# Mixing stage: transposes and gate logits in one product of 160 columns, keys and values in two row tiles, Gram product with one column of ones

**Profile.** One profiled execution on the slowest core, in us unless ns is written; L12 is line 12 of the kernel. 1 busy time (PEld: TensorE's weight loads), 2 busy tenths in 40 slices (PEclk: granted clock), 3 DMA queues, 4 the chain that ended last, 5 costly groups with the idle time before them and its releaser, 6 DMA issues. The chain is left out here.

```text
span 2016.9 us, 42253 instructions
## 1 busy us (share of the span) xinstructions
PE 1680.1 (83%) x12394; PEld 1007.3 (50%) x12395; DVE 1493.2 (74%) x4270; ACT 1120.3 (56%) x1836; POOL 1061.1 (53%) x1228
## 2 busy tenths in 40 slices
PE   4888748899899899899578988888872899999997
PEld 2555522222222222222156766666751778888886
DVE  5999937989888998898537777767772556666664
ACT  2888845556556555655366666656651344444443
POOL 0000036656656656655003666656666477777776
PEclk9888879999999999999789999999985999999999
DMA  7555711322222322221200000000001322222221
GB/s 166 133 130 128 216 42 42 126 85 97 111 83 83 125 83 97 111 83 43 42 1 5 30 28 30 27 25 29 28 31 35 65 65 61 67 70 71 68 61 31
DMA packets 117622, 143.92 MB, mean 71 GB/s; under 512 B 16462, under 2 KB 103361, under 8 KB 113296
## 3 DMA queue, kind: packets, MB, share of 16 engines
q1 hardware_dynamic: 101136, 123.34, 21.6%
q0 software_dynamic: 16384, 19.37, 3.0%
HBM read 101.69 MB, written 45.09 MB: 73 GB/s over the span
## 5 line engine op out<-in xcount | busy, mean ns | idle before, releaser
L1784 POOL DMA_INDIRECT out_h<-y,x_rows x320 | 315.0, 984 | 140.7 <-issue 93.3
L1013 POOL TENSOR_TENSOR tree<-xs 128x1024 f32<-128x1024 f32 x64 | 155.4, 2428 | 255.0 <-POOLq L75 252.5
L1729 ACT ACTIVATE act<-p_h 128x512 f32<-128x512 f32 x160 | 95.6, 597 | 249.9 <-PE p_h L1687 249.9
L1529 POOL DMA_INDIRECT pages<-rows,place_i x192 | 194.9, 1015 | 67.6 <-issue 67.3
L1761 DVE SCALAR_TENSOR_TENSOR hid<-p_h,x_rows,act 128x128 f32<-128x128 f32 x640 | 180.2, 344 | 37.2 <-ACT act L1729 31.9
L1711 PE MATMUL p_y<-w,hid_t 128*128 x1280 | 177.0, 279 | 20.8 <-issue 19.4
L741 PE MATMUL p_kv<-xs,wk 64*64 64x512 f32 x1024 | 153.0, 668 | 48.4 <-DVE qk L952 48.3
L937 DVE TENSOR_TENSOR w_wide<-p_kv,w_wide 128x1024 f32<-128x1024 f32 x128 | 155.8, 1221 | 37.5 <-ACT w_wide L866 25.6
L1687 PE MATMUL p_h<-w,xt 128*128 x1280 | 169.9, 274 | 12.5 <-DVE hid L1761 9.4
L952 DVE TENSOR_TENSOR qk<-p_kv,qs 128x1024 f32<-128x1024 f32 x128 | 153.3, 1217 | 34.4 <-PE p_kv L741 34.4
L1711 PEld LDWEIGHTS p_y<-w,hid_t 128*128 128x128 f32 x1280 | 155.5, 190 | 38.9 <-issue 38.6
(11 more groups left out here) (288 smaller groups left out, 4079.7 us busy)
## 6 DMA issues: line engine op xcount, KB each, us to landing
xs<-in_x SPq DMA_DIRECT2D x32, 2048.0 KB, 8.1
pages<-pad SPq DMA_DIRECT2D x16, 1320.0 KB, 9.2
x_rows<-pages SPq DMA_DIRECT2D x160, 132.0 KB
out_h<-y,x_rows POOLq DMA_INDIRECT x320, 2.1
ids<-in_ids SPq DMA_DIRECT2D x16, 256.0 KB, 5.4
pos<-in_pos SPq DMA_DIRECT2D x16, 256.0 KB, 3.4
pages<-rows,place_i POOLq DMA_INDIRECT x192, 2.3
raw<-in_w SPq DMA_DIRECT2D x4, 512.0 KB, 8.3
```

Of the source, the lines that this page charges most:

```text
L1013: G.tensor_tensor(tree1[:, :].rearrange("p (y rowx) -> p y rowx", rowx=128), halves[:, rows, 0, :], halves[:, rows, 1, :], ALU.add).then_i ...
L1529: G.indirect_dma_start(out=n.pages, out_offset=bass.IndirectOffsetOnAxis(ap=place_i[:, (u - 8) % 4, r:r + 1], axis=0), in_=rows[:, (u - 8) ...
L1784: nc.gpsimd.indirect_dma_start(out=out_rows, out_offset=bass.IndirectOffsetOnAxis(ap=rows[:, uo, j, ROW_NO:ROW_NO + 1], axis=0), in_=y[:, ...
```

**Old kernel.**

| what | value |
|---|---|
| time, median of 3 | 2021.02 us (2018.97 to 2022.57) |
| profiled execution | 2019.63 us, its span 2016.9 us |
| TensorE matmul busy over the span | 1680.1 us, 83% |
| VectorE busy | 1493.2 us, 74% |
| ScalarE busy | 1120.3 us, 56% |
| mixing stage, 1200 to 1250 us: TensorE | 45.07 of 50 us, granted clock 1.00 |
| mixing stage, 1200 to 1250 us: VectorE, ScalarE | 39.62 and 32.75 of 50 us |

**Computes.**

```python
qkv = jnp.einsum('bnc,oc->bno', x, W_qkv) + b_qkv
qkv = qkv.reshape(B, HW, HEADS, 3 * HEADC).transpose(0, 2, 1, 3)
q, k, v = jnp.split(qkv, 3, axis=-1)
k = _layernorm(k, kln_w, kln_b)
v = _layernorm(v, vln_w, vln_b)
kv = jnp.einsum('bhnd,bhne->bhde', k, v) / HW
out = jnp.einsum('bhnd,bhde->bhne', q, kv)
...
return jax.nn.gelu(proj, approximate=False) + bias
...
logits = jnp.einsum('bsd,de->bse', x, gate_w) + gate_b
```

**Modification.** Three products of the mixing stage are rewritten, and one is moved in TensorE's order.

- The gate logits and the transposes of `xn2` become one product for each tile of tokens, with 128 columns of identity and 32 of gate weights on the right; the bias of the logits follows in one product for all three tiles. The logits now stand in `p_cent2`, next to the transposed values.
- Keys and values are formed per sample: the bias first, 384 columns for each sample and bank, then for each tile of tokens and sample a product over 64 rows in a row tile of its own, 128 columns.
- The Gram product has keys and one column of ones on the right (129 columns) in place of keys and a copy of the key bias (256 columns); VectorE multiplies the column out with a prepared factor, in a second instruction.
- As `p_cent2` now holds the logits, `d_cent` waits for `e_at`, and it stands behind the Gram product.

```diff
+        mask_w = ctx.enter_context(nc.sbuf_tensor("mask_w", [P, P], FP32))
...
-                nc.vector.tensor_tensor(n.kv_fix[:, 0, :], n.kv_fix[:, 1, :], k_w, ALU.mult)
+                nc.vector.tensor_tensor(n.kv_fix[:, 0, :], mask_w[:, :], k_w, ALU.mult)
+                nc.vector.tensor_tensor(n.kv_fix[:, 1, :], mask_w[:, :], k_b, ALU.mult)
...
-        kv_n = sb("kv_n", [P, T3, 3, P])
+        V_AT = P + 4
+        kv_n = sb("kv_n", [P, T3, 2 * V_AT])
...
+        turn_and_gate = n.w[:, W_AT["turn"][0]:W_AT["gate"][1]]
+        X_W = P + 2 * E_N
+        logits_of = lambda r: p_cent2[:, X_W * (r // 2) + P + E_N * (r % 2):X_W * (r // 2) + P + E_N * (r % 2) + E_N]
+        turned_x = p_cent2[:, 0:T3 * X_W].rearrange("p (t w) -> p t w", t=T3)[:, :, 0:P]
...
             @block.tensor
...
-                    if on[4]:
-                        pe.wait_ge(s["c_added"], d + 1)
-                        wait(pe, s["d_lo"], d)
-                        mm(p_cent2[:, 0:TOK], K("center"), mixed[:, (u - 4) % 2, :], start=True, stop=True).then_inc(s["d_cent"], 1)
                     if on[6]:
...
                         for t in range(T3):
-                            mm(p_first[:, 0:2 * P], kv_n[:, t, 2, :], kv_n[:, t, 0:2, :], start=(t == 0), stop=(t == T3 - 1), skip_group_check=True)
-                            last = mm(p_first[:, 2 * P:3 * P], W("kv_ln_b")[:, P:2 * P], kv_n[:, t, 0, :], start=False, stop=(t == T3 - 1), skip_group_check=True)
+                            mm(p_first[:, 0:P + 1], kv_n[:, t, V_AT:V_AT + P], kv_n[:, t, 0:P + 1], start=(t == 0), stop=(t == T3 - 1), skip_group_check=True)
+                            last = mm(p_first[:, 2 * P:3 * P], W("kv_ln_b")[:, P:2 * P], kv_n[:, t, 0:P], start=False, stop=(t == T3 - 1), skip_group_check=True)
                         last.then_inc(s["c_m"], 1)
+                    if on[4]:
+                        pe.wait_ge(s["c_added"], d + 1)
+                        wait(pe, s["d_lo"], d)
+                        read("e_at", e + 1)
+                        mm(p_cent2[:, 0:TOK], K("center"), mixed[:, (u - 4) % 2, :], start=True, stop=True).then_inc(s["d_cent"], 1)
                     if on[0]:
                         pe.wait_ge(s["a_sq"], a + 1)
...
                         for t in range(T3):
-                            out = p_second[:, 32 * t:32 * t + 32]
-                            mm(out, xn2[:, t:TOK:T3], W("gate"), start=True, stop=False)
-                            last = mm(out, H16("ones16"), n.bias_parts[:, 4 * C:4 * C + 32], start=False, stop=True)
-                        last.then_inc(s["d_logits"], 1)
-                        for t in range(T3):
-                            last = turn(p_cent2[:, P * t:P * t + P], xn2[:, t:TOK:T3], K("ident"))
-                        last.then_inc(s["d_xt"], 1)
+                            mm(p_cent2[:, X_W * t:X_W * t + X_W], xn2[:, t:TOK:T3], turn_and_gate, start=(t == 0), stop=(t == T3 - 1), skip_group_check=True)
+                        mm(p_cent2[:, 0:T3 * X_W].rearrange("p (t w) -> p t w", t=T3)[:, :, P:X_W], H16("ones16"),
+                           n.bias_parts[:, 4 * C:4 * C + 32].unsqueeze(1).broadcast_to([P, T3, 32]), start=False, stop=True,
+                           skip_group_check=True).then_inc(s["d_logits"], 1)
...
                         wait(pe, s["b_n"], a)
+                        for smp in range(2):
+                            mm(p_kv[smp][:, 0:T3 * P], H16("ones16"),
+                               n.bias_parts[:, 0:4 * C].rearrange("p (a s c) -> p a s c", a=2, s=2)[:, :, smp, :].unsqueeze(1).broadcast_to([P, T3, 2, C]),
+                               start=True, stop=True)
+                        pe.sem_inc(s["b_go"], 1)
                         for t in range(T3):
-                            out = (p_kv0 if t < 2 else p_kv1)[:, 256 * (t % 2):256 * (t % 2) + 256]
-                            mm(out, xn[:, u % 4, P * t:P * t + P], n.mkv[:, :, :, :].rearrange("p a b c -> p (a b c)"),
-                               start=True, stop=False)
-                            last = mm(out, H16("ones16"), n.bias_parts[:, 0:4 * C], start=False, stop=True)
+                            for smp in range(2):
+                                half = slice(C * smp, C * smp + C)
+                                last = mm(p_kv[smp][:, P * t:P * t + P], xn[half, u % 4, P * t:P * t + P], n.mkv[half, :, smp, :],
+                                          start=False, stop=True, tile_position=(C * smp, 0), skip_group_check=True)
                         last.then_inc(s["b_kv"], 1)
...
             @block.scalar
...
-                        A(kv_sq[:, 0:2, :], p_kv0[:, :].rearrange("p (t c) -> p t c", t=2), ACT.Square)
-                        A(kv_sq[:, 2, :], p_kv1[:, 0:4 * C], ACT.Square).then_inc(s["b_sq"], 1)
+                        for smp in range(2):
+                            last = A(kv_sq[:, smp, :, :].rearrange("p t c -> p (t c)"), p_kv[smp][:, 0:TOK], ACT.Square)
+                        last.then_inc(s["b_sq"], 1)
...
             @block.vector
...
-                            last = V.max_index(best_at[:, r, :], best[:, r, :], p_second[:, E_N * r:E_N * r + E_N])
+                            last = V.max_index(best_at[:, r, :], best[:, r, :], logits_of(r))
...
-                        V.tensor_tensor(kv_w[:, :, :], p_first[:, 0:3 * P].rearrange("p (k e) -> p k e", k=3), n.kv_fix[:, :, :], ALU.mult).then_inc(s["c_w"], 1)
+                        V.tensor_tensor(kv_w[:, 0:3:2, :], p_first[:, :].rearrange("p (k e) -> p k e", k=2)[:, :, 0:P], n.kv_fix[:, 0:3:2, :], ALU.mult)
+                        V.tensor_tensor(kv_w[:, 1, :], p_first[:, P:P + 1].broadcast_to([P, P]), n.kv_fix[:, 1, :], ALU.mult).then_inc(s["c_w"], 1)
```

More of the change, by code:

```diff
@@ L158 @@
            ("mproj", 128), ("mproj_b", 1), ("kv_ln_w", 256), ("kv_ln_b", 256),
-           ("gate", 32), ("gate_b", 32), ("w3", E_N * C),
+           ("turn", 128), ("gate", 32), ("gate_b", 32), ("w3", E_N * C),
            ("c1", 4 * 128), ("c1_b", 1), ("c2", 5 * 64), ("c2_b", 1), ("c3", 3 * 2), ("c3_b", 1),
@@ L204, in pack_weights @@
         put(name, np.concatenate([np.tile(g[k].reshape(C), 2), np.tile(g[v].reshape(C), 2)])[None, :])
+    put("turn", np.eye(P))
     both("gate", g["L0_ffn_gate_w"])
@@ L308, in _ @@
                 k_w, k_b = W("kv_ln_w")[:, 0:P], W("kv_ln_b")[:, 0:P]
-                nc.vector.tensor_scalar(n.kv_fix[:, 1, :], K("mask4"), W("mv_ln_w"), None, ALU.mult).then_inc(split, 1)
+                nc.vector.tensor_scalar(mask_w[:, :], K("mask4"), W("mv_ln_w"), None, ALU.mult).then_inc(split, 1)
                 nc.vector.tensor_tensor(n.kv_fix[:, 2, :], K("mask4"), k_w, ALU.mult)
@@ L1061, in mixing @@
         p_cent, p_cent2, p_kv0, p_kv1, p_first, p_second, p_third, p_fourth = bank
+        p_kv = (p_kv0, p_kv1)
         T3 = TOK // P
@@ L1071, in mixing @@
         xn2 = sb("xn2", [P, TOK])
-        kv_sq = sb("kv_sq", [P, T3, 4 * C])
+        kv_sq = sb("kv_sq", [P, 2, T3, 2 * C])
         kv_ss, kv_log, kv_std, kv_eased, kv_inv = (sb(x, [P, T3 * C]) for x in ("kv_ss", "kv_log", "kv_std", "kv_eased", "kv_inv"))
-        kv_n = sb("kv_n", [P, T3, 3, P])
+        V_AT = P + 4
+        kv_n = sb("kv_n", [P, T3, 2 * V_AT])
         kv_w = sb("kv_w", [P, 3, P])
@@ L1107, in mixing @@
         names = ("a_cent a_sq a_var a_log a_rstd a_xn a_added b_kv b_sq b_ss b_log b_std b_eased b_inv b_n bk_set "
-                 "c_m c_w c_g c_gcopy c_h c_bias c_hcopy c_proj c_gelu c_added d_cent d_sq d_var d_log d_rstd d_xn d_logits d_ht d_xt "
+                 "c_m c_w c_g c_gcopy c_h c_bias c_hcopy c_proj c_gelu c_added d_cent d_sq d_var d_log d_rstd d_xn d_logits d_ht "
                  "d_hcopy d_hi d_lo e_go e_top e_at e_gap e_order e_twice e_duo e_same e_hot e_same_before e_before e_code "
@@ L1111, in mixing @@
                  "f_wrapped f_end f_edge f_edge1 f_edge2 f_limit f_state "
-                 "g_new g_front g_wide g_moved g_address g_ahead g_place f_go h_go")
+                 "b_go g_new g_front g_wide g_moved g_address g_ahead g_place f_go h_go")
         s = {name: n.sem("m_" + name) for name in names.split()}
@@ L1116, in mixing @@
         K = lambda name: n.f[:, F32_AT[name][0]:F32_AT[name][1]]
+        turn_and_gate = n.w[:, W_AT["turn"][0]:W_AT["gate"][1]]
+        X_W = P + 2 * E_N
+        logits_of = lambda r: p_cent2[:, X_W * (r // 2) + P + E_N * (r % 2):X_W * (r // 2) + P + E_N * (r % 2) + E_N]
+        turned_x = p_cent2[:, 0:T3 * X_W].rearrange("p (t w) -> p t w", t=T3)[:, :, 0:P]
+        by_tile = lambda t: t.rearrange("p (t s) c -> p t s c", t=T3)
         H16 = lambda name: n.h[:, F16_AT[name][0]:F16_AT[name][1]]
@@ L1169, in body @@
                            start=True, stop=True).then_inc(s["g_new"], 1)
-                    if on[4]:
-                        pe.wait_ge(s["c_added"], d + 1)
-                        wait(pe, s["d_lo"], d)
```

(39 more changed lines are left out.)

**After the run.** Slower: a run takes 1.4% more time than it did.

The changed kernel takes 2049.61 us, the median of four runs (2045.51 to 2055.49), against 2020.8 us before. The ratio is 1.0145, with a 95% interval of 1.0117 to 1.0172: about 29 us slower. The profiled execution took 2045.51 us, its span 2043.7 us. Over that span TensorE is busy for 1661.6 us, 18.5 us less than before: there is less work, and it takes longer.

A forecast was written before the change was run, and what follows sets the result against it. The prediction took the mixing step as bound by a chain of TensorE and ScalarE taking turns; 1.34 - 0.54 - 0.35 = +0.45 us for each of about 32 steps, +14 us, gave 2035 us, range 2016 to 2050.

The forecast's parts named there:

- What bounds the stage: Mixing stage, 14.8 us a step: a chain in which TensorE and ScalarE take turns waiting, with room on VectorE.
- The late square and table load, +1.34 us: Mixing step: logarithm 4.23 us after the Gram product's start instead of 2.89, 1.34 us later, Gram saving included.
- Gate and transposes, -0.54 us: Mixing step: 480 columns at the Gram product's price, with bias and page product, take about 1.1 us instead of 1.64.
- Keys and values, -0.35 us: Mixing step, 1.71 us before: saves nothing if weight loads set the pace, about 0.68 if row tiles overlap; 0.35 taken.
- The sum for a step, +0.45 us: Each mixing step: 1.34 - 0.54 - 0.35 = +0.45 us.
- from +0.45 us for a step to +14 us for the kernel: Whole kernel: +0.45 us for each of about 32 mixing steps makes +14 us.
- The way to the other side, 1971 us if the late load were absorbed: Mixing step 1.57 us shorter if TensorE's work alone set the pace, about 1971 us; faster by over 0.2%: chance 0.2.

**Why the prediction was right in its direction and too low in its size.**

The changed kernel is 29 us slower because one product was moved: the centering product, which reads `mixed`, stands behind the Gram product, which puts a square and a table load of 1.28 us into the chain to the logarithm, and the longer wait for that logarithm lets TensorE's clock fall in about every second step. With this product alone put back the kernel takes 1973.07 us instead of 2049.61. The chain was in the prediction; the clock was not.

**What bounds the stage: right.** A step was read as a chain in which TensorE and ScalarE take turns. TensorE has less work after the change (1661.6 us busy, 1680.1 before), and the kernel is slower by 29 us.

**The late square and table load, +1.34 us: right, and the main cause.** ScalarE runs, in the order of its instructions, the square of that product, then a table load of 1.28 us, then the logarithm on which all the rest of the step hangs. Before, square and load ran while TensorE did the Gram product; now they begin when it has ended, as they need the product behind it. The logarithm starts 4.17 us after the Gram product's start instead of 2.89, 1.28 us later; the way from square to logarithm takes 1.91 us, 0.11 less than was taken for it. With the centering product put back into its old place and all else of the change kept, the kernel takes 1973.07 us, 2.5% less than before the change instead of 1.45% more. With the load alone moved ahead of that square it takes 1992.91 us. With the move alone, without the rewritten products, it takes 2142.95 us, and in its steps at full clock the logarithm starts 1.91 us later and the step is 1.89 us longer.

**Gate and transposes, -0.54 us: the right sign, mis-sized.** One run added ten spare products in TensorE's wait for the logarithm to the changed kernel, which kept the clock at 1.00 (called the filled run below). In it gate and transposes take 1.36 us where they took 1.64: 0.28 less, about half of what was forecast. The price per column was taken from the Gram product, 1.77 ns; 480 columns would be 0.85 us by it. The six passes took 1.16. Their weights are columns taken with a stride of three, and one load of them lasts 0.26 us in the mean, against 0.19 for the Gram product's; that the stride is the reason was not tested alone.

**Keys and values, -0.35 us: about right.** This was put halfway between no gain and two row tiles fully side by side (0.68). The stretch takes 1.28 us instead of 1.71, 0.43 less. Six products of two passes and 128 columns would be 1.36 us in series at 1.77 ns for a column; they take 0.86. So the two row tiles seem to overlap, but not by a full factor of two. The Trainium skill, "TensorEngine Tiling (Array Packing)", Key Properties, says that tiles load weights and multiply independently of each other, and that a change of the tiling mode drains the engine. The shorter time agrees with the first; a gap of 0.32 us stands on the weight queue ahead of these loads, and no run here separates a drain from it.

**The sum for a step, +0.45 us: right at full clock.** A step of the filled run has +1.29 us (Gram product to logarithm), -0.28 (gate and transposes), -0.43 (keys and values) and -0.08 (from the projection to the Gram product), which is +0.50. The time of that run is only 0.34% above the kernel before, 7 us, and its mean step is only 0.31 us longer (468.7 us over 31 steps, against 459.2). In the trace of the kernel before two steps, from 1325.6 us, took 18.81 and 17.45 us instead of 14.83, 6.6 us in all: in the first TensorE waited 4.11 us for VectorE, which itself sat idle for 4.92 us with no releaser in the profile, and the clock was at 0.50 for about the first 6 us of the second. Such a stall stands in the trace with the centering product put back too (TensorE waited 2.65 us for VectorE at 1321 us), and not in that of the changed kernel; its cause is open.

**The step that failed: from +0.45 us for a step to +14 us for the kernel.** The prediction multiplied by 32 and took it that every product would run at the speed it had before, so TensorE's clock stood in the sum at nothing. The runs put it at about 22 us. The longer wait for the logarithm leaves TensorE with little to do, and then its clock falls. Windows of 1 us of the changed kernel (window, length, busy time of TensorE, its weight loads, VectorE, ScalarE, GpSimd, granted clock, DMA share, GB/s):

```profile
1202.00:1203.00 1.00, 0.77 (x2) 0.15 (x2) 0.96 (x5) 0.23 (x2) 0.96 (x1) 1.00 0.00 0
1203.00:1204.00 1.00, 0.51 (x2) 0.54 (x3) 0.83 (x7) 1.00 (x3) 0.88 (x1) 0.74 0.00 0
1204.00:1205.00 1.00, 1.00 (x7) 1.00 (x6) 0.82 (x4) 0.40 (x2) 0.69 (x2) 0.50 0.19 68
1205.00:1206.00 1.00, 1.00 (x7) 0.87 (x6) 1.00 (x11) 0.28 (x1) 0.69 (x2) 0.50 0.01 0
1206.00:1207.00 1.00, 1.00 (x7) 1.00 (x6) 0.96 (x3) 0.00 (x0) 0.98 (x2) 0.55 0.20 68
1207.00:1208.00 1.00, 1.00 (x8) 1.00 (x7) 0.00 (x0) 0.77 (x3) 0.02 (x1) 1.00 0.20 68
```

And its timeline in the same stretch:

```profile
1200.79 0.49 PE L1215 MATMUL mix<-hot,h 128*128 128x120 f16 x6 [1.34 <-ACT log L1309]
...
1203.49 1.62 PE L1229 MATMUL mix<-w,kv_w 128*128 128x128 f32 x6 [0.72 <-issue]
...
1204.90 0.64 PE L1230 MATMUL mix<-w,kv_const 128*128 128x128 f32 x2
...
1205.97 0.73 PE L1241 MATMUL mix<-g_t,w 128*128 128x128 f32 x2
...
1207.05 1.31 PE L1247 MATMUL mix<-w,xn 128*128 128x160 f32 x6
```

TensorE had waited 1.34 us ahead of the product at 1200.79 us (line 1215) and was busy for 0.21, 0.66, 0.77 and 0.51 us in the four windows from 1200. In the last of them the granted clock falls from 1.00 to 0.50, from 2.4 to 1.2 GHz, just as the full work resumes, and it comes back late in the window of 1206. From line 1229 to line 1247 it takes 3.56 us, where the same products took 2.18 us before: 1.38 us for one fall of the clock.

It does not happen in every step: of the 24 steps between 1098 and 1491 us, from Gram product to Gram product, 11 take 15.3 or 15.4 us at a clock of 1.00, and 13 take 16.5 to 18.0 us, with one fall in each. The mean step is 1.1 us longer than before, and about 0.8 of that is the clock (15.9 us, against 15.1 us in the filled run). The filled run shows it: more work, a clock of 1.00 in every window of 50 us from 1100 to 1450 us, and 2027.04 us instead of 2049.61. So of the 29 us about 22 are the clock, and the other 7 are the longer chain less the savings and less the two slow steps of the kernel before. Chain and clock both come from the same place in the order: when the load alone was moved, TensorE's weight load waited 0.24 us for the logarithm instead of 1.52, and the clock was 1.00 in every window of 50 us from 1100 to 1450 us.

The Trainium skill, "TensorE: Matmul & The Clock Gate", HAM oscillation, describes kernels in which waits between bursts of products let the clock fall to half again and again, so that each burst starts slow. This trace agrees in kind, with 1.38 us lost in the shown step, but a wait of 1.34 us with thin work around it was enough here, and only about every second one was followed by a fall. In the kernel before, the same weight load waited 0.27 us (at 1210.39 us), and the clock was 1.00 in most windows.

**The way to the other side, 1971 us if the late load were absorbed:** it did not come by itself, but with the centering product put back the time is 1973.07 us, close to that sum.

**What to carry to other kernels.**

When a product moves in one engine's order, follow its reader on the other engine and everything that stands behind that reader: here a square carried a table load of 1.28 us with it into the chain, and a saving of about 46 us, which the kernel shows with this product in its old place, became a loss of 29. Put a table load ahead of the wait, not behind the work that waits. When a change lengthens TensorE's wait, add the fall of its clock to the sum: look at the granted clock in short windows of the stretch, and fill the wait with spare products to see how much of a loss is the clock.

**What the runs showed that was not expected.**

How long the clock stays low varies widely: about 3.4 us in the shown step of the changed kernel and about 7 us in its step at 1234 us, but about 10 us in most steps of the kernel with the move alone. In the one that was looked at in windows of 1 us, TensorE was busy all of that time but for one window (0.28). That made the move alone cost 123 us where 60 to 90 were expected. Whether it falls at all varies too: from 1216 us TensorE of the changed kernel was busy for 0.06, 0.60, 0.66 and 0.38 us in four windows of 1 us, no more than in the step shown above, and the clock stayed at 1.00. What decides when the clock falls and when it comes back was not settled by these runs.

Ten products of 256 columns whose results nobody reads (1.26 us in each step) made the changed kernel faster by 1.1%.
